# Zero-padded contractions, written-out group passes and a reordered head in a two-layer language-model tower

### Which function is being tuned?

```python
h = _L0_tok_ref(...)                        # gathers, layer norm, wvec[wids] @ g2b_w.T + g2b_b, gate
h = h + _L0_attn_ref(_layernorm(h), ...)    # X @ Wq, Wk, Wv, Wu, Wg (192 deep), prefix sums, 12 heads of 16, @ Wo
h = h + _L0_ffn_ref(_layernorm(h), ...)     # routed attention or mixing, then gelu(n2 @ W1 + bf1) @ W2
h = h + _L1_attn_ref(_layernorm(h), ...)    # 12 heads of 16:
    # qm = einsum('bhsd,dr->bhsr', q, M_U); km = einsum('rd,bhtd->bhrt', M_V, k)
    # attn = softmax(qm @ km * scale); out = attn @ v
h = h + _L1_ffn_ref(_layernorm(h), ...)     # 8 experts, top 2, 192 -> 768 -> 192
```

### What was edited?

Three things are done at once. The contractions are padded with zero rows: the weight tiles and the transposed activations get 128 partitions (KR) in place of 96 or 97, the added rows are zero, and the helper `both` contracts over all 128; layer 1's logits contract 32 rows in place of 16 and 17. The numbers computed stay the same. The three `joint` passes are written out in the instruction stream of every engine in place of a loop, so that all waits compare with constants. In the head, the fold's matmuls are interleaved with the first group's word vectors, VectorE's copies of the folded weights move behind the first group's token work, GpSimd takes over one fill, and weights that came in two loads (96 rows and one row) come in one.

```diff
+KR = 128
-        w_g2b = sb("w_g2b", [97, D])
-        w_l0 = sb("w_l0", [CW, C, 4 * D + 3 * H])
+        w_g2b = sb("w_g2b", [KR, D])
+        w_l0 = sb("w_l0", [KR, C, 4 * D + 3 * H])
...
-        xT = sb("xT", [97, C, G * 128])
-        nT = sb("nT", [97, C, G * 128])
+        xT = sb("xT", [KR, C, G * 128])
+        nT = sb("nT", [KR, C, G * 128])
...
-            with act.Fori(0, NG - 1) as g:
+            for g in range(NG - 1):
                 joint(g + 1, g)
...
+            pool.memset(arena_b[:, 2 * G * D:2 * G * D + 48 * 64], 0.0).then_inc(fills, 1)
...
-            step(fill(gT[64:96, :, :], 0.0))
+            step(fill(gT[64:KR, :, :], 0.0))
+            step(fill(xT[CW:KR, :, :], 0.0))
+            step(fill(nT[CW:KR, :, :], 0.0))
...
+            token_stats(0)
             dve.wait_ge(setup_p, 1)
             assert step(nc.vector.tensor_copy(mqk, PA[0:HD, 0, 0:HD])) == V_MQK
+            token_apply(0)
             dve.wait_ge(setup_p, 2)
             assert step(nc.vector.tensor_copy(um[:, 0, :], PB[0:97, 0, 0:D])) == V_UM
-            token_stats(0)
-            token_apply(0)
...
-            def both(o, l, r, rows=(CW, CW)):
+            def both(o, l, r, rows=(KR, KR)):
 
                 mm(o, l(0)[0:rows[0]], r(0)[0:rows[0]], True, False)
                 return mm(o, l(1)[0:rows[1]], r(1)[0:rows[1]], False, True)
...
-                    inc(both(psl(PB, b, D), lambda c: nT[:, c, tok(b)], lambda c: w_fv[:, c, :], KC), "v2p")
+                    inc(both(psl(PB, b, D), lambda c: nT[:, c, tok(b)], lambda c: w_fv[:, c, :]), "v2p")
...
-                        r = slice(32 * i_, 32 * i_ + HD)
+                        r = slice(32 * i_, 32 * i_ + 32)
                         i = mm(sec(b, wide)[:, i_, j * 128:(j + 1) * 128], q1k1[r, 0, j, tok(b)], q1k1[r, 1, j, tok(b)])
...
-                        r = slice(32 * i_, 32 * i_ + HD + 1)
+                        r = slice(32 * i_, 32 * i_ + 32)
                         i = mm(sec(b, wide)[:, i_, j * 128:(j + 1) * 128], q1k1[r, 1, j, tok(b)], q1k1[r, 0, j, tok(b)])
...
     def by_rows(m):
-        return m.reshape(C, CW, -1).transpose(1, 0, 2)
+        return np.pad(m.reshape(C, CW, -1).transpose(1, 0, 2), ((0, KR - CW), (0, 0), (0, 0)))
```

More of the change, by code:

```diff
@@ L116, in build @@
         sc = sb("sc", [128, 8])
-        w_g2b = sb("w_g2b", [97, D])
-        w_l0 = sb("w_l0", [CW, C, 4 * D + 3 * H])
-        w_l0o = sb("w_l0o", [CW, C, D])
+        w_g2b = sb("w_g2b", [KR, D])
+        w_l0 = sb("w_l0", [KR, C, 4 * D + 3 * H])
+        w_l0o = sb("w_l0o", [KR, C, D])
         rtau = sb("rtau", [128, H])
         taumu = sb("taumu", [1, D])
[L122 to L129, removed]
+        w_fq = sb("w_fq", [KR, C, D])
+        w_fk = sb("w_fk", [KR, C, D])
+        w_fv = sb("w_fv", [KR, C, D])
+        w_fm = sb("w_fm", [KR, C, D])
+        w_1q = sb("w_1q", [KR, C, H, 32])
+        w_1k = sb("w_1k", [KR, C, H, 32])
+        w_1v = sb("w_1v", [KR, C, H, HD + 1])
+        w_gate = sb("w_gate", [KR, C, NE])
         w_b2 = sb("w_b2", [NE, D])
@@ L133, in build @@
         arena_e7 = arena_e[:, NE * W1:]
-        w_up = arena_e7[0:CW, 0:C * F].rearrange("p (c n) -> p c n", c=C)
+        w_up = arena_e7[:, 0:C * F].rearrange("p (c n) -> p c n", c=C)
         w_down = arena_e7[:, C * F:C * F + FJ * D].rearrange("p (j n) -> p j n", j=FJ)
-        w_fo = arena_e7[0:97, C * F + FJ * D:2 * C * F].rearrange("p (c n) -> p c n", c=C)
+        w_fo = arena_e7[:, C * F + FJ * D:2 * C * F].rearrange("p (c n) -> p c n", c=C)
         arena_w = sb("arena_w", [128, NE * FJ * D])
@@ L198, in build @@
         ct = [0]
-        mT = part(arena_b, ct, [C, G * 128], 97)
+        mT = part(arena_b, ct, [C, G * 128])
         k2T = part(arena_b, ct, [C, G * 128], CW)
@@ L209, in build @@
         hb = sb("hb", [128, G, D])
-        xT = sb("xT", [97, C, G * 128])
-        nT = sb("nT", [97, C, G * 128])
-        gT = sb("gT", [97, G, 128])
+        xT = sb("xT", [KR, C, G * 128])
+        nT = sb("nT", [KR, C, G * 128])
+        gT = sb("gT", [KR, G, 128])
         st = sb("st", [128, 3, G, 6])
@@ L240, in build @@
         nmask = sb("nmask", [128, G])
-        sT = sb("selT", [CW, C, G, KSEL + 1])
+        sT = sb("selT", [KR, C, G, KSEL + 1])
         poolT = sb("poolT", [CW, C, G])
@@ L244, in build @@
         nx = sb("nx", [HC * KSEL, 3, G, C])
-        ctxT = sb("ctxT", [97, C, G, KSEL])
+        ctxT = sb("ctxT", [KR, C, G, KSEL])
         r1 = sb("r1", [128, G, H])
@@ L341, in build @@
         KC = (97, 96)
-        V_EMPTY, V_TAU = 2, 20
-        V_MQK, V_UM, V_FOLDED = 21, 22, 30
-        V_SETUP = 35
+        V_EMPTY, V_TAU = 2, 24
+        V_MQK, V_UM = 25, 26
+        V_SETUP = 38
         R_DONE = 17
@@ L375, in _ @@
             load(cst[:, :], a["consts"], ld_const)
-            load(w_g2b[0:96, :], a["g2b"][0:96], ld_tok)
-            load(w_g2b[96:97, :], a["g2b"][96:97], ld_tok)
+            load(w_g2b[:, :], a["g2b"], ld_tok)
             load(tau[:, 0, :], a["log_tau"].partition_broadcast(128), ld_l0)
@@ L401, in base_rows @@
                         .then_inc(s["base_out"], 16)
-            with sp.Fori(0, NG - 1) as g:
+            for g in range(NG - 1):
                 base_rows(g)
@@ L583, in back @@
                 scatter_done(tb)
-            pool.wait_ge(ld_tok, 96)
+            pool.wait_ge(ld_tok, 80)
             token_root(0)
@@ L590, in _ @@
             front(0)
-            with pool.Fori(0, NG - 1) as g:
+            for g in range(NG - 1):
                 joint(g + 1, g)
@@ L639, in _ @@
             for dst, n in ((w_fq, "fWq"), (w_fk, "fWk"), (w_fv, "fWv"), (w_fo, "fWo"), (w_fm, "fWm")):
-                load(dst[0:CW, :, :], a[n][0:CW], ld_ffn)
-            for dst, n in ((w_fv, "fWv"), (w_fo, "fWo"), (w_fm, "fWm")):
-                load(dst[96:97, :, :], a[n][96:97], ld_ffn)
+                load(dst[:, :, :], a[n], ld_ffn)
             load(cols[:, :, :], a["cols"], ld_ffn)
@@ L730, in sel_evac @@
                 for c in range(C):
-                    A(sT[:, c, :, :], PA[0:CW, c, 0:G * (KSEL + 1)].rearrange("p (b k) -> p b k", b=G), ACT.Identity,
+                    A(sT[0:CW, c, :, :], PA[0:CW, c, 0:G * (KSEL + 1)].rearrange("p (b k) -> p b k", b=G), ACT.Identity,
                       bias=b1c[:, c:c + 1], scale=g1c[:, c:c + 1]).then_inc(*done("selT"))
@@ L1089, in _ @@
             assert step(fill(empty[:, :, D + 1:D + 2].bitcast(I32), NOBODY)) == V_EMPTY
-            step(fill(gT[64:96, :, :], 0.0))
[L1091 to L1094, removed]
+            step(fill(gT[64:KR, :, :], 0.0))
+            step(fill(xT[CW:KR, :, :], 0.0))
+            step(fill(nT[CW:KR, :, :], 0.0))
+            step(fill(ctxT[CW:KR, :, :, :], 0.0))
+            step(fill(sT[CW:KR, :, :, :], 0.0))
             step(fill(mx1, 0.0))
@@ L1099, in _ @@
             dve.wait_ge(setup_v, n)
+            step(fill(gT[96:97, :, :], 1.0))
+            step(fill(xT[96:97, :, :], 1.0))
+            step(fill(nT[96:97, :, :], 1.0))
+            step(fill(ctxT[96:97, :, :, :], 1.0))
             step(fill(w_1k[96:97, 0, :, HD:HD + 1], -1.0))
             step(fill(w_1v[96:97, 0, :, HD:HD + 1], 1.0))
-            dve.wait_ge(ld_tok, 96)
+            dve.wait_ge(ld_tok, 80)
             step(T(pos_type[:, :], pos_type[:, :], typer, ALU.add))
@@ L1137, in _ @@
             step(TS(first_row[:, 0, :], con("iota8"), float(REGION), None, ALU.mult))
-            n = step(T(taumu[0:1, :].rearrange("p (h d) -> p h d", h=H), mu_row[0:1, :].rearrange("p (h d) -> p h d", h=H),
-                       bc(tau[0:1, 1, :], 2, HD), ALU.mult))
+            step(T(taumu[0:1, :].rearrange("p (h d) -> p h d", h=H), mu_row[0:1, :].rearrange("p (h d) -> p h d", h=H),
+                   bc(tau[0:1, 1, :], 2, HD), ALU.mult))
+            step(fill(QC[:, 3, 0:384], 0.0))
+            dve.wait_ge(setup_p, 3)
+            for w_, (dst, src, lo) in enumerate(((w_1q, PC, 0), (w_1k, PC, D), (w_1v, PB, 0))):
+                for c in range(C):
+                    n = step(nc.vector.tensor_copy(dst[0:KC[c], c, :, 0:HD],
+                                                   src[0:KC[c], c, lo:lo + D].rearrange("p (h d) -> p h d", h=H)))
             assert n == V_SETUP, n
             dve.wait_ge(setup_v, n)
+            dve.wait_ge(fills, 4)
             token_dot(0)
@@ L1701, in _ @@
             front(0)
-            with dve.Fori(0, NG - 1) as g:
+            for g in range(NG - 1):
                 joint(g + 1, g)
@@ L1788, in tr @@
                 return nc.tensor.transpose(o, i, ident[0:k, 0:k])
[L1790 to L1802, removed]
             def w(turn, name, n):
@@ L1979, in mix @@
                 for b in (2 * hf, 2 * hf + 1):
-                    inc(both(psl(PA, b, D), lambda c: mT[:, c, tok(b)], lambda c: w_fm[:, c, :], KC), "mix")
+                    inc(both(psl(PA, b, D), lambda c: mT[:, c, tok(b)], lambda c: w_fm[:, c, :]), "mix")
             def probs_T(ta, hf):
@@ L1998, in selected @@
```

(33 more changed lines are left out.)

### What does the profiler show before the change?

One profiled execution on the slowest core, in us unless ns is written; L12 is line 12 of the kernel. 1 busy time (PEld: TensorE's weight loads), 2 busy tenths in 40 slices (PEclk: granted clock), 3 DMA queues, 4 the chain that ended last, 5 costly groups with the idle time before them and its releaser, 6 DMA issues.

```text
span 991.4 us, 16418 instructions
## 1 busy us (share of the span) xinstructions
PE 778.5 (79%) x5452; PEld 591.5 (60%) x5453; DVE 521.7 (53%) x1730; ACT 306.1 (31%) x689; POOL 240.6 (24%) x303
## 2 busy tenths in 40 slices
PE   2556578989778898987888886978875399999993
PEld 2335456556667555665655465754454388989893
DVE  4655667654677665558766375881134333333330
ACT  0123141614423162433225343322221033333331
POOL 3403012520013332001353100132000323333332
PEclk9977778979767698968779895777855599999997
DMA  7930000000000100000030000018002212222221
GB/s 222 411 135 7 1 1 12 11 1 2 1 1 33 35 6 1 2 1 1 33 41 0 1 2 1 3 53 281 0 1 97 73 22 43 38 40 38 40 32 11
DMA packets 29587, 42.97 MB, mean 43 GB/s; under 512 B 5327, under 2 KB 24349, under 8 KB 29518
## 3 DMA queue, kind: packets, MB, share of 16 engines
q1 hardware_dynamic: 19156, 30.59, 9.2%
q0 software_dynamic: 8752, 9.07, 5.8%
q10 hardware_dynamic: 1610, 2.40, 0.7%
HBM read 20.64 MB, written 22.09 MB: 43 GB/s over the span
## 4 chain that ended last, share of the span: by engine, by line
issue 42%; PE 30%; POOL 13%; DVE 7%; DMA 5%; ACT 2%; SPq 1%; another core or an unknown queue 1%; POOLq 0%; DVEq 0%; ACTq 0%
PE qa L1785 13%; PE qc L1785 12%; POOL slots L525 3%; PE qc L1788 3%; DMA out<-qk_T 3%; POOL arena_w L438 3%; PE qa L1788 2%; POOL arena_b L508 1%; DMA tok_no<-in_tok_no 1%; POOL tk L464 1%; POOL hb L486 1%; POOL rs_a L472 1%; POOL tk L461 1%; DMA arena_w<-in_word_emb,idx_cur 1%; DVE arena_w L1416 1%
## 5 line engine op out<-in xcount | busy, mean ns | idle before, releaser
L1785 PE MATMUL qa<-arena_b 128*128 128x128 f32 (+2 forms) x688 | 78.6, 299 | 8.8 <-ACT arena_b L752 7.9
L1785 PE MATMUL qc<-arena_w,big 128*128 x468 | 82.8, 327 | 1.4 <-DVE qk_T L1765 1.4
L1785 PEld LDWEIGHTS qa<-arena_b 128*128 128x128 f32 (+2 forms) x688 | 69.1, 200 | 19.0 <-ACT arena_b L752 8.8
L1785 PEld LDWEIGHTS qc<-arena_w,big 128*128 128x128 f32 x468 | 75.1, 190 | 2.1 <-issue 2.0
L995 ACT ACTIVATE big<-qa,arena_b 128x128 f32<-128x128 f32 x156 | 43.1, 375 | 95.1 <-PE qc L1785 72.4
L1754 DVE COPY arena_b<-qc 128x256 f32<-128x256 f32 x39 | 16.6, 425 | 98.5 <-PE qc L1788 91.8
L607 POOL DMA_INDIRECT out<-qk_T x39 | 60.9, 1563 | 21.6 <-POOL spare L606 12.7
L1416 DVE TENSOR_REDUCE arena_w<-qc 128x6 f32<-128x768 f32 x28 | 25.8, 954 | 75.8 <-PE qc L1785 75.8
L1785 PE MATMUL qa<-w_l,nT 96*128 96x384 f32 (+1 forms) x128 | 53.0, 580 | 0.0
L1785 PE MATMUL qc<-qk_T 17*128 17x128 f32 (+2 forms) x680 | 38.0, 356 | 14.4 <-DVE qk_T L1422 10.9
L508 POOL TENSOR_TENSOR arena_b<-arena_w,ck 128x576 f32<-128x576 f32 x16 | 18.5, 1165 | 123.2 <-PE qa L1788 67.3
(11 more groups left out here) (349 smaller groups left out, 1684.4 us busy)
## 6 DMA issues: line engine op xcount, KB each, us to landing
slots<-xk SPq DMA_DIRECT2D x1, 13192.0 KB, 40.8
arena_e<-in_w SPq DMA_DIRECT2D x8, 579.0 KB, 5.4
arena_w<-in_w SPq DMA_DIRECT2D x8, 576.0 KB, 9.1
qk_T<-slots SPq DMA_DIRECT2D x39, 97.0 KB, 1.9
out<-hb SPq DMA_DIRECT2D x16, 96.0 KB
arena_e<-in_W ACTq DMA_DIRECT2D x2, 576.0 KB
out<-qk_T POOLq DMA_INDIRECT x39, 3.5
w_l<-in_w_l SPq DMA_DIRECT2D x1, 603.0 KB
```

Of the source, the lines that this page charges most:

```text
L1785: return nc.tensor.matmul(o, l, r, start=start, stop=stop)
```

### How long did it take before?

| | |
|---|---|
| time before, median of 3 runs | 992.86 us (992.0 to 993.26) |
| profiled execution, its own time | 993.31 us |
| its span in the trace | 991.4 us |
| mean granted TensorE clock | 0.828 of full |
| TensorE matmuls busy | 778.5 us (79%), 5452 |
| TensorE weight loads busy | 591.5 us (60%), 5453 |
| VectorE busy | 521.7 us (53%) |
| ScalarE busy | 306.1 us (31%) |
| GpSimd busy | 240.6 us (24%) |
| the chain that ended last | issue 42%, TensorE 30%, GpSimd 13%, VectorE 7%, DMA 5% |

### What happened to the run time?

Faster: a run takes 4.3% less time than it did.

The changed kernel takes 951.43 us (median of 10 runs, 946.62 to 958.15) against 993.77 us for the kernel before in the same comparison: a ratio of 0.957, 95% interval 0.9532 to 0.9607. That is 42.3 us less, where 33 were forecast.

A forecast was written before the change was run, and what follows sets the result against it. The prediction took TensorE, through its granted clock, to bound the kernel where the change acts. Its terms, 23 + 7 + 2 + 2 - 1 = 33 us off 992.9, gave 960 us, 80% range 925 to 990.

The forecast's parts named there:

- The rival that zero rows leave the clock where it is: Whole kernel: clock unmoved, longer instruction stream and bigger loads slow head and pass borders, about 996 us; slower given 0.10.
- The forecast's own ground: Last group: 25 us at 80% busy, mostly 16- and 17-row contractions, clock 0.50; expert stage, 128 rows, 1.00.
- the half that it gave away: Middle passes: VectorE and waits between engines take back half of 46 us matmul time saved, leaving 23.
- The formula: One middle pass: 138.33 x (1 - 0.80/0.90) = 15.4 us of matmul time saved.
- The three passes: Middle passes: fuller contractions lift the clock from 0.80 to 0.90, saving 23 us after half is taken back.
- The last group's attention: Last group's attention: clock 0.75 instead of 0.50 saves a third of 20.09 us, about 7.
- The written-out passes: Middle passes: dropped register waits, seen as TensorE weight loads at "issue" nearly all hidden behind matmuls, save 2 us.
- The head: Kernel's head: new order saves perhaps 2 us, more bytes of padded weights cost 1.

### Why was the prediction right, and where its sum was off?

The forecast was 960 us with a range of 925 to 990; the kernel takes 951.43 us against 993.77, a ratio of 0.957. The mechanism that carried the sum is the one measured; two terms had the wrong size.

The main cause is the zero rows, by way of TensorE's clock. With everything else of the change kept and the contractions cut back to 96, 97, 16 and 17 rows, the kernel took 984.36 us (0.9882 of the kernel before); with the zero rows it is 0.957. That is 3.1 of the 4.3 points (a point is 0.01 of the time before, 9.9 us), about 31 us. The mean granted clock lay between 0.830 and 0.833 in every run without the zero rows, and between 0.871 and 0.893 in every run with them. The zero rows add nothing to a matmul and take nothing from it at either level: a logits matmul takes 270 ns at the upper level with 16, 17 or 32 rows, and 416 ns at the lower. What moves is how long the upper level is granted. In the three passes it was granted more in every trace: a clock of 0.89 to 0.92 in the three kernels with all zero rows, and of 0.80 to 0.87 in the three without any. In the last group it is not so sure: in the 25 us from its first logits matmul on, the clock was 0.53 before and 0.93 after, but in one kernel with the same zero rows, the one with a loop on TensorE alone, it was 0.60. The rival that zero rows leave the clock where it is, for about 996 us, is ruled out by the times and clocks of all runs.

The forecast's own ground for this was thinner than its result. It set 25 us of the last group at 80% busy and a clock of 0.50 against the expert stage at 1.00, but TensorE is 99% busy there, so that those two rows do not part the rows of a contraction from the time in use. The runs that cut the rows back part them. The clocks that it put into the sum, 0.90 and 0.75, and the half that it gave away, were assumed and read from no row; that 0.90 was nearly met is in part luck. The formula also takes matmul time as the inverse of the clock, while a logits matmul takes 416 ns and not 540 at the lower level against 270 at the upper: for the second pass it gives 17.3 us at the 0.91 that came out, where 14.6 were measured.

On this the Trainium skill, in "TensorE: Matmul & The Clock Gate", section "What's actually happening", says that the clock gate is set by how busy TensorE has lately been. Time in use alone does not tell it here: in the second pass TensorE is busy 84% of the time without the zero rows (137.30 us of 163.90, clock 0.84) and 83% with them (126.99 of 153.90, clock 0.92), on the same number of instructions, and what differed in the work was the number of rows.

The three passes: forecast was a clock from 0.80 to 0.90, 15.4 us of matmul a pass, half of it taken back by VectorE and the waits, 23 us in all. With the passes still a loop, so that only the rows differ, the clock of the second pass went from 0.80 to 0.91, its matmul time fell by 14.6 us and its length by 10.3. The clock and the matmul time were right in size; the share taken back was 30% and not half, and the three passes gave 31.2 us in those traces (504.4 to 473.2), of which some is that the slower of the two is 5 us above its kernel's median. Written out on both sides they gave 19.5 us (485.8 to 466.3): the unpadded passes had a higher clock written out (0.87, 0.84 and 0.82) than in a loop (0.80 in each). The forecast of 23 lies between the two.

The last group's attention: forecast was a clock of 0.75 and 7 us. The stretch gained 8.6 us from the rows with loops and 14.3 us written out. The term was too small in these traces: it counted 25 us of logits at 0.75, where 0.93 came out, and left out what the 128-row contractions give in the same stretch: with the logits cut back alone the stretch was 134.3 us, with the 128-row contractions cut back alone 132.9, with both cut back 140.6, and with nothing cut back 126.3. In the kernel with a loop on TensorE alone, where the clock fell back in the logits, the same stretch took 134.5 us with nothing cut back, so a good half of the 14.3 us can be missing from an execution.

The written-out passes: forecast was 2 us, read from TensorE's weight loads that stood at "issue". This is the step that failed, in its size and in where it looked. With the loop put back on all five engines the kernel took 960.27 us (0.9652), and with the loop put back on TensorE alone 960.26 us (0.9642): some 7 to 8 us (2 to 13 by the intervals), and as far as they tell all of it TensorE's. The 80 us of weight loads at "issue" are the same with and without loops (78.8 against 81.5 us in the same 470 us), so they do not price the loop. What the traces show in their place is a stop at the two borders between passes, where TensorE jumps back: 3.6 us in which no matmul runs and none waits for another engine, and then the eight transposes that open a pass in 1.94 us, at a clock of 0.50, in place of 1.17 at 1.00. A row of the kernel before showed it (these transposes, 2.92 us idle, released by "issue"), and the forecast did not use it. With the slower work right behind them the two borders cost 8.0 us, but that this is the whole of the loss is not shown: pass 3, which holds the second border, came out only 0.5 us longer with TensorE's loop, and the stretch with the last group 8.2 us longer, with its clock at 0.60 in place of 0.93.

The Trainium skill, in "Runtime: NRT & Kernel Launch", section "Instruction fetch mechanics", states that a taken branch to a page of instructions not at hand stops the engine for a fetch, and that this is a reason to unroll. The trace agrees: the only matmuls of the three passes that the kernel before shows idle at "issue" are those behind the two jumps, 5.7 us together, and in it, as with TensorE's loop put back, a load of 16 KB on the queue that the profile calls "instruction" starts within 0.3 us of the last matmul ahead of each jump. Written out, the same transposes wait 0.42 and 0.75 us, for VectorE, and no such load starts within 10 us of them. The load itself lasts 1.6 to 1.7 us of the 3.6; what the rest is no run here shows.

The head: forecast was 2 us from the new order less 1 for bigger loads. With both other parts undone the kernel took 995.43 us, a ratio of 0.9982 with an interval of 0.9958 to 1.0007, so the head's worth, 1.8 us and at most 4, is not told from nothing.

So the sum came out 9 us short, most of it in two of its terms: the written-out passes (about 8 us and not 2) and the rows (about 31 to 33 us by the ratios and not 30). What stays open is why the two paddings need each other in the passes: alone the 32 rows of the logits were worth 0.7 point (not clear of nothing, since the intervals touch) and the 128 rows of the other contractions 1.0 point, together 3.1. And it stays open what makes the clock in the last group's logits fall back in one execution and not in another.

### What carries over to other kernels?

Where TensorE is busy and its granted clock is low, look at how many rows its contractions use before looking for more work or fewer waits: zero rows cost no matmul time here, and raising 96 to 128 and 16 to 32 took 3 points off the kernel. Judge such padding with both narrow and wide contractions padded, since here either alone gave a third of the gain or less. Price a loop on TensorE at its borders, by the idle time ahead of the first matmul of a pass and the slower matmuls behind it, not by the weight loads that stand at "issue". And look at the clock of a stretch in more than one trace before reading a cause from it: the same padded logits ran at 0.93 in one and at 0.60 in another.

### What did the runs show of the hardware?

Four things had not been expected. In the logits, 32 rows in place of 16 or 17 gave about as much as the wide contractions did: cutting the logits' rows back alone cost 2.1 points, cutting the 128-row contractions back alone 2.4. In the three passes the two together give more than the sum of the parts (19.5 us against 0.6 and 8.5 in the traces, and a clock of 0.89 to 0.92 where either alone left it at 0.84 to 0.88). In the last group's logits, 32 rows went with a clock of 0.87 to 0.93 in three traces of four, and with 0.60 in the fourth, while 16 and 17 rows never went above 0.60. And a loop's border stops TensorE for 3.6 us, during which 16 KB are loaded on the instruction queue, and costs more than the stop: at the first border the next eight transposes took 1.94 us in place of 1.17, and a block of projections 11.7 us in place of 10.5.
